# A fused transformer layer: three float32r passes for the first products, and attention's rare products in 32-column tiles

**Trace summary.** How to read it: one execution, slowest core, us unless ns; L and a number is a source line. 1 busy time by engine, 2 the same in 40 slices (tenths; PEclk the granted TensorE clock), 3 DMA queues, 4 the chain that set the end, 5 groups by cost and what they waited for, 6 DMA issues and landing times.

```text
span 2353.8 us, 75860 instructions
## 1 busy us (share of the span) xinstructions
PE 2233.9 (95%) x33120; PEld 1212.4 (52%) x33120; DVE 1605.3 (68%) x3223; ACT 1576.5 (67%) x3102; POOL 474.7 (20%) x1070
## 2 busy tenths in 40 slices
PE   5999999999985999999999999999999999999998
PEld 3565656565542455454545545455454545545443
DVE  6233333241544988888898888888888888888850
ACT  2334343433114788888888888888888888888887
POOL 2101111111001121221213222131222213223132
PEclk9999999999997999999999999999999999999998
DMA  5343464232114112111212222122221212211011
GB/s 185 119 132 113 128 132 145 95 101 67 55 39 84 34 41 45 39 44 35 63 36 61 54 43 63 34 63 50 47 53 44 63 35 62 53 43 45 3 58 37
DMA packets 99808, 155.46 MB, mean 66 GB/s; under 512 B 13122, under 2 KB 79828, under 8 KB 99476
## 3 DMA queue, kind: packets, MB, share of 16 engines
q1 hardware_dynamic: 96788, 149.68, 24.3%
q10 hardware_dynamic: 2688, 0.92, 0.2%
HBM read 98.72 MB, written 51.71 MB: 64 GB/s over the span
## 4 chain that ended last, share of the span: by engine, by line
PE 57%; DVE 9%; issue 2%; ACT 1%; DMA 1%; SPq 0%; POOL 0%; POOLq 0%; ACTq 0%
PE ring L188 18%; PE sc L971 18%; PE pv L999 17%; DVE ring L201 6%; DVE mx L199 2%; PE sc L1014 2%; PE sc L1030 1%; ACT pr L910 1%; DVE mx L201 1%; DMA wo<-in_b 1%; PE sc L1022 0%; SPq L213 0%; DVE negm L1056 0%; PE sc L1007 0%; SPq L234 0%
## 5 line engine op out<-in xcount | busy, mean ns | idle before, releaser
L910 ACT ACTIVATE pr<-sc 128x512 f32<-128x512 f32 (+3 forms) x2560 | 1282.9, 535 | 229.8 <-PE sc L971 176.1
L201 DVE CUSTOM_DVE_ANT_0 ring<-ring,mask 128x640 f32<-128x640 f32 (+2 forms) x976 | 864.5, 913 | 103.0 <-PE ring L188 92.2
L971 PE MATMUL sc<-qs,ks 99*32 99x512 bf16 (+3 forms) x10240 | 880.8, 349 | 35.3 <-DMA wo<-in_b 30.9
L188 PE MATMUL ring<-ks,qs 96*32 96x512 bf16 (+3 forms) x10576 | 673.5, 336 | 31.3 <-DVE mx L201 25.7
L999 PE MATMUL pv<-pr,vq 128*17 128x256 f32 (+1 forms) x9216 | 671.3, 367 | 6.2 <-issue 4.5
L199 DVE TENSOR_REDUCE mx<-ring 128x1 f32<-128x768 f32 (+3 forms) x496 | 475.3, 958 | 126.1 <-PE ring L188 122.6
L971 PEld LDWEIGHTS sc<-qs,ks 99*32 99x32 bf16 x10240 | 272.9, 95 | 316.4 <-issue 52.9
L188 PEld LDWEIGHTS ring<-ks,qs 96*32 96x32 bf16 x10576 | 251.8, 96 | 321.7 <-DVE mx L201 111.2
L847 POOL TENSOR_SCALAR_AFFINE_SELECT pr<-pr 128x256 f32<-128x256 f32 x512 | 205.0, 406 | 871.9 <-ACT pr L910 869.7
L999 PEld LDWEIGHTS pv<-pr,vq 128*17 128x17 f32 x9216 | 246.5, 98 | 151.5 <-issue 20.2
L573 PE MATMUL psH<-xnT,eff 128*128 128x512 f32 x512 | 232.4, 603 | 8.7 <-ACT g L499 8.7
(11 more groups left out here) (77 smaller groups left out, 1077.0 us busy)
## 6 DMA issues: line engine op xcount, KB each, us to landing
qk_scr<-parts SPq DMA_DIRECT2D x64, 384.0 KB, 3.2
qs<-qk_scr SPq DMA_DIRECT2D x96, 256.0 KB, 4.1
ks<-qk_scr SPq DMA_DIRECT2D x96, 256.0 KB, 4.1
v_scr<-vp SPq DMA_DIRECT2D x64, 136.0 KB, 2.8
vq<-v_scr SPq DMA_DIRECT2D x16, 544.0 KB, 3.7
x_in<-in_x SPq DMA_DIRECT2D x16, 512.0 KB, 3.9
y<-in_x SPq DMA_DIRECT2D x16, 512.0 KB, 4.4
y_scr<-y SPq DMA_DIRECT2D x16, 512.0 KB, 2.9
```

Of the source, the lines that this page charges most:

```text
L188: ins = pe.matmul(pair[r:r + COLS, at + k1:at + k1 + w], q[0:KROWS, h, t * P + r:t * P + r + COLS], k[0:KROWS, h, k0 + k1:k0 + k1 + w], st ...
L201: ins = nc.vector.tensor_tensor_reduce(out=piece, in0=piece, in1=mask[:, MW - keys:MW], scale=1.0, scalar=NEG, op0=ALU.add, op1=ALU.max, a ...
L910: nc.scalar.activation(pr[h // 2][probs(n, s)][:, h % 2, q0:], sc[i % 3][:, q0:], ACT.Exp).then_inc(sc_done, 1)
L971: ins = pe.matmul(to[r:r + COLS, q0:], k[:, h, j * P + r:j * P + r + COLS], q[:, h, c * CH + q0:(c + 1) * CH], start=True, stop=True)
```

**Starting point.**

| what | before |
|---|---|
| time, median of 3 runs | 2353.41 us (2348.85 to 2356.43) |
| the profiled execution's own time | 2355.62 us |
| its span | 2353.8 us |
| TensorE busy | 2233.9 us (95%) |
| VectorE / ScalarE / GpSimd busy | 1605.3 / 1576.5 / 474.7 us |
| TensorE busy in 115 to 210 us | 94.20 of 95.00 us, granted clock 1.00 |
| TensorE busy in 700 to 800 us | 66.56 of 100.00 us, granted clock 0.83 |
| VectorE and ScalarE busy in 115 to 210 us | 38.23 and 31.69 us |

**Reference program.**

```python
B, S, D, H = 4, 2048, 256, 16; DH = 16        # HID = 1024, all float32
xn = layernorm(x)
Q, K, V = xn @ WQ + bQ, xn @ WK + bK, xn @ WV + bV     # 16 heads of 16
A = softmax(where(causal, Q K^T / sqrt(DH), -1e5))
attn = einsum('bhsd,de->bse', A V, WO) + H * bO
h = xn @ W1^T + scale * (xn @ m1[b]^T) + b1            # m1, m2: products of 16 rows of xn of batch b
ffn = gelu(h) @ W2^T + scale * (gelu(h) @ m2[b]^T) + b2
out = x + attn + ffn
```

**Change tried.** In the front, the hidden products and those of queries and keys take float32r operands: weights and turned chunk are each kept as a high part (a copy rounded to float32r) and a low part (the rest), and a product is high x high + high x low + low x high, accumulated in PSUM. The value projection and the second feed-forward product stay float32, from a turned chunk (`xnT`) that has one buffer now in place of three. ScalarE makes the high parts, VectorE the low ones. `add_rows` is cut in two, `own_hidden` and `own_output`, one slot later; `qk32` takes the place of `rest`.

In attention, transposes become products with the identity in tiles of 32 columns, the four parts of a chunk's sum are turned into four quarters of the partitions by one group, and the output weights stand four times in a zeroed `wo`, one copy at each quarter. The wait for the output weights moves from the start of TensorE's list to `heads_out`.

```diff
-        xnT = sb("xnT", [P, XT, KD, CH])
+        xnT = sb("xnT", [P, KD, CH])
+        xh = sb("xh", [P, XT, KD, CH], F32R)
+        xl = sb("xl", [P, XT, KD, CH], F32R)
...
                 def load_own(b):
+                    if b >= 1:
+                        sp.wait_ge(eff1_ready, b)
+                    sp.dma_start(eff1[:], W1T.rearrange("(c p) h -> p c h", p=P)).then_inc(own1_loaded, 16)
                     if b >= 2:
                         sp.wait_ge(y_made, 2 * CB * (b - 1))
-                    sp.dma_start(eff1[b % 2][:], W1T.rearrange("(c p) h -> p c h", p=P)).then_inc(own_loaded[b % 2], 16)
-                    sp.dma_start(eff2[b % 2][:], W2T.rearrange("(c p) o -> p c o", p=P)).then_inc(own_loaded[b % 2], 16)
+                    sp.dma_start(eff2[b % 2][:], W2T.rearrange("(c p) o -> p c o", p=P)).then_inc(own2_loaded[b % 2], 16)
...
+                def high_weights():
+                    nc.scalar.activation(wh[:], w_sb[:, 0:2], ACT.Identity).then_inc(wh_ready, 1)
+
+                def high_own(b):
+                    act.wait_ge(rows1_ready, b + 1)
+                    if b >= 1:
+                        act.wait_ge(h_ready, HT * CB * b)
+                    nc.scalar.activation(eh[:], eff1[:], ACT.Identity).then_inc(eh_ready, 1)
...
+                    if m >= 1:
+                        act.wait_ge(v_ready, 2 * m)
+                        act.wait_ge(xl_ready, m)
+                    if m % CB == 1:
+                        act.wait_ge(odd_ready, m // CB + 1)
+                    nc.scalar.activation(xh[:, m % XT], psT[:], ACT.Identity)
+                    nc.scalar.activation(xnT[:], psT[:], ACT.Identity).then_inc(xnT_ready, 1)
 
                 def out(m):
...
+                def in_parts(to, high, low, u):
+
+                    terms = [(w[:, d], xs[:, u, d]) for d in range(KD) for w, xs in ((high, xh), (high, xl), (low, xh))]
+                    for k, (w, xs) in enumerate(terms):
+                        ins = pe.matmul(to, w, xs, start=k == 0, stop=k == len(terms) - 1)
+                    return ins
+
                 def projections(m):
                     u = m % XT
                     if m == 0:
                         pe.wait_ge(w_loaded, 16 * W_DMAS)
+                        pe.wait_ge(wl_ready, 1)
                     pe.wait_ge(xnT_ready, m + 1)
+                    pe.wait_ge(xl_ready, m + 1)
                     for k in range(4):
                         if 4 * m + k >= 2:
                             pe.wait_ge(qk_out, 4 * m + k - 1)
-                        for d in range(KD):
-                            ins = pe.matmul(psQK[:, k % 2], w_sb[:, k // 2, d, (k % 2) * P:(k % 2 + 1) * P], xnT[:, u, d],
-                                            start=d == 0, stop=d == KD - 1)
+                        at = slice((k % 2) * P, (k % 2 + 1) * P)
+                        ins = in_parts(psQK[:, k % 2], wh[:, k // 2, :, at], wl[:, k // 2, :, at], u)
...
-                            pe.wait_ge(eff1_ready, KD * (b + 1))
-                        for d in range(KD):
-                            ins = pe.matmul(psH[k % 2][:], eff1[b % 2][:, d, k * P:(k + 1) * P], xnT[:, u, d], start=d == 0, stop=d == KD - 1)
-                        ins.then_inc(h_ready, 1)
+                            pe.wait_ge(eff1_ready, b + 1)
+                        at = slice(k * P, (k + 1) * P)
+                        in_parts(psH[k % 2][:], eh[:, :, at], el[:, :, at], u).then_inc(h_ready, 1)
...
+                def low_weights():
+                    dve.wait_ge(wh_ready, 1)
+                    nc.vector.tensor_tensor(wl[:], w_sb[:, 0:2], wh[:], ALU.subtract).then_inc(wl_ready, 1)
+
+                def low_turned(m):
+                    dve.wait_ge(xnT_ready, m + 1)
+                    if m >= XT:
+                        dve.wait_ge(h_ready, HT * (m - XT + 1))
+                    nc.vector.tensor_tensor(xl[:, m % XT], xnT[:], xh[:, m % XT], ALU.subtract).then_inc(xl_ready, 1)
+
+                def own_hidden(b):
+
+                    dve.wait_ge(own1_loaded, 16 * (b + 1))
                     dve.wait_ge(even_loaded, 16 * (b + 1))
                     dve.wait_ge(odd_ready, b + 1)
                     for c in range(KD):
                         for i in range(RANKS):
                             at = slice(D * i, D * (i + 1))
-                            ins = nc.vector.scalar_tensor_tensor(w1[:, c, at], even[:, i], odd[:, c, i:i + 1], w1[:, c, at], ALU.mult, ALU.add)
-                        ins.then_inc(eff1_ready, 1)
+                            ins = nc.vector.scalar_tensor_tensor(eff1[:, c, at], even[:, i], odd[:, c, i:i + 1], eff1[:, c, at], ALU.mult, ALU.add)
+                    ins.then_inc(rows1_ready, 1)
+                    dve.wait_ge(eh_ready, b + 1)
+                    if b >= 1:
+                        dve.wait_ge(h_ready, HT * CB * b)
+                    nc.vector.tensor_tensor(el[:], eff1[:], eh[:], ALU.subtract).then_inc(eff1_ready, 1)
+
+                def own_output(b):
+                    w2 = eff2[b % 2]
+                    dve.wait_ge(own2_loaded[b % 2], 16 * (b // 2 + 1))
...
+                    if i == -1:
+                        low_weights()
                     if i + 1 < NCH and i >= LAG:
                         inverse(i + 1)
                     if 0 <= i < NCH:
                         split(i)
+                    if 0 <= i < NCH and i % CB == 1:
+                        own_hidden(i // CB)
                     if 0 <= i - LAG:
                         finish(i - LAG)
-                    if 0 <= i < NCH and i % CB == 0:
-                        add_rows(i // CB)
+                    if 0 <= i < NCH and i % CB == 1:
+                        own_output(i // CB)
+                    if i + 1 < NCH:
+                        low_turned(i + 1)
 
 
 def attend(nc, shared, weights, qk_scr, v_scr, m_scr, y_scr, out):
@@ -744,9 +803,9 @@
         zn = sb("zn", [P, TT, GH, DH])
...
-        zs = [sb(f"zs{v}", [P, KT, ZR]) for v in range(2)]
-        zT = sb("zT", [ZR, CH])
-        wo = sb("wo", [ZR, D])
+        zs = [sb(f"zs{v}", [P, KT, COLS]) for v in range(2)]
+        zT = sb("zT", [P, P])
+        wo = sb("wo", [P, TT, D])
...
+                sp.wait_ge(wo_cleared, 1)
+                for t in range(TT):
+
+                    r = COLS * t
+                    sp.dma_start(wo[r:r + DH, t], WO).then_inc(wo_loaded, 16)
+                    sp.dma_start(wo[r + DH:r + DH + 1, t], bO.rearrange("(a n) -> a n", a=1)).then_inc(wo_loaded, 16)
+                    sp.dma_start(wo[r + DH + 1:r + DH + 2, t], b2.rearrange("(a n) -> a n", a=1)).then_inc(wo_loaded, 16)
...
+                nc.gpsimd.memset(wo[:], 0.0).then_inc(wo_cleared, 1)
+                for v in range(2):
+                    nc.gpsimd.memset(zs[v][:], 0.0).then_inc(zs_cleared, 1)
+                pool.wait_ge(zs_cleared, 2)
...
-                    pe.transpose(to[:, 0:P], negm[:], ident[:]).then_inc(sc_ready, 1)
+                    for r in range(0, GH * KT, COLS):
+                        ins = pe.matmul(to[r:r + COLS, 0:P], negm[:, r:r + COLS], ident[:], start=True, stop=True)
+                    ins.then_inc(sc_ready, 1)
 
                 def turn_values(n, c):
                     g = CB * n + c
                     to = score_bank(("z", n, c))
                     pe.wait_ge(zt_done, g + 1)
                     for t in range(TT):
-                        ins = pe.transpose(to[:, t * P:(t + 1) * P], zt[g % 2][:, t * P:(t + 1) * P], ident[:])
+                        for r in range(0, P, COLS):
+
+                            ins = pe.matmul(to[r:r + COLS, GH * VW * t:GH * VW * (t + 1)], zt[g % 2][:, t * P + r:t * P + r + COLS], used,
+                                            start=True, stop=True)
                     ins.then_inc(sc_ready, 1)
 
                 def turn_sum(m):
@@ -1019,21 +1094,21 @@
                     to = score_bank(("sum", m))
                     pe.wait_ge(z_added, CB * (QB * b + QB - 1) + c + 1)
                     for t in range(TT):
-                        ins = pe.transpose(to[0:ZR, t * P:(t + 1) * P], zs[b % 2][:, TT * c + t], ident[:])
+                        ins = pe.matmul(to[COLS * t:COLS * (t + 1), 0:P], zs[b % 2][:, TT * c + t], ident[:], start=True, stop=True)
                     ins.then_inc(sc_ready, 1)
 
                 def heads_out(m, half):
                     to = score_bank(("out", m, half))
                     pe.wait_ge(sc_done, SC["sum", m] + 1)
+                    pe.wait_ge(wo_loaded, 16 * 3 * TT)
                     for t in range(2):
-                        at = P * (2 * half + t)
-                        ins = pe.matmul(to[:, D * t:D * (t + 1)], zT[:, at:at + P], wo[:], start=True, stop=True)
+                        for r in range(0, P, COLS):
+                            ins = pe.matmul(to[r:r + COLS, D * t:D * (t + 1)], zT[:, r:r + COLS], wo[:, 2 * half + t], start=True, stop=True)
```

(56 more changed lines are left out.)

**Effect.** New time over old: 0.9639, so faster.

The changed kernel takes 2267.3 us (median, 2265.53 to 2269.93), the kernel before 2352.1 us beside it. The ratio is 0.9639, 95% interval 0.962 to 0.9659: 85 us less, between 80 and 89.

The account below looks back on a forecast made before the run. TensorE was taken to bound both front and attention; 59 us less in the front, 27 at attention's start and 5 from tiles sum to 91, so 2262 us, between 2232 and 2300.

Parts of the forecast that it names:

- Float32r streams about one column per cycle: Front, hidden and query/key products: if float32r streams one column per cycle, three passes cost 0.65 us against 0.86 before.
- The strongest way to the other side: Front: float32r passes at float32's rate, 0.43 us each, 161 us more against 32 saved, about 2480 us; slower had chance 0.10.
- A product costs 0.65 us, 384 of them save 81 us: Front, 256 hidden and 128 query/key products: three passes of 0.22 us, about 0.21 us less each, 81 us less.
- Its first figure for a product before, 0.91 us: Front: each old product shows as two records and was priced at 232.4/256 = 0.91 us.
- 22 us come back: Front: ScalarE's second chunk copy, 1.08 us, delays the first GELU; TensorE idles some 1.4 us more in 16 slots.
- The idle 30.9 us for the output weights go, 27 us with the clock: Attention's start: the wait moves to the first output product, 24 us less, plus some 3 for the clock.
- nothing new would bind but clearing buffers and the first values: Attention's start, wait moved: GpSimd's buffer clearing and the first values' load then bind, leaving 24 us less.
- the 3 us that the forecast counted for the clock: Attention's start: some 3 us less since the clock need not recover from idling.
- Tiles for the rare products save 5 us: Attention: 32-column tiles save array changes around some 140 groups of products but need more instructions; 5 us less, an estimate.
- 59 against 45: Front as a whole: 81 us saved by shorter products, 22 given back by TensorE's waits, 59 us less.

**Why the prediction was right, and where its steps missed.**

The forecast was 2262 us (2232 to 2300), and the kernel took 2267.3. The outcome has three causes, and the largest is the front's shorter products, 45 of the 85 us. Put into the kernel before one after the other, moving the wait for the output weights alone brought 23 us (19 to 28), the changed front on top of it 45, and the 32-column tiles on top of both 16 by the ratios, 19 by medians; but for rounding these are the 85 us measured together. Two more runs check this. With the passes put back to float32 and all copies kept, the kernel took 2319.4 us, 49 us more by the ratios and 52 by medians. With only the tiles put into the kernel before, it gained 25 us (21 to 29); why this is more than the 16 to 19 us on top of the others is not shown, and the uncertainty of the latter, some 7 us, covers most of it.

- **Float32r streams about one column per cycle, so three passes beat two float32 records: right.** The strongest way to the other side, a pass as dear as a float32 record, did not come: passes start 0.229 us apart, float32 records 0.429.
- **A product costs 0.65 us, 384 of them save 81 us: the mechanism right, the term too large.** Three passes took 0.69 us, not 0.65, and the saving is 0.858 - 0.687 = 0.171 us each, 66 us. The forecast took its distance for float32r from bf16 tiles and from 256-column float32 records. (Its first figure for a product before, 0.91 us, was busy time by count; the sum rightly used 0.86.) Passes cut to 256 columns started 0.118 us apart: the columns set the distance, not the weight loads.
- **22 us come back, as ScalarE's second copy of the turned chunk makes TensorE wait 1.4 us more in each of 16 slots: the sum near, its parts not, which is luck.** TensorE's idle time from 15 us to the front's end rose from 25.1 to 45.8 us, 20.6 more. But the wait for GELU, which TensorE needs before it may write a bank of the hidden product again, grew by 0.87 us in 13 slots, and a wait of 3.5 us at the first one went: 8.7 us became 16.6. With the passes back at float32 and both copies kept it was 0.59 us a slot where it was 0.40 before and 1.27 in the changed kernel, so the second copy makes 0.19 us of the growth and the shorter passes the other 0.68. The rest came once each, where the forecast had nothing: 9.3 us for the low parts of batch 0's own weights, 6.4 for the first chunk's low part and 3.8 at the first projection, against some 8 us of waits of the kernel before that are gone.
- **The idle 30.9 us for the output weights go, 27 us with the clock: half right.** The gap before the first score shrank by 27.1 us. What failed is the step that nothing new would bind but clearing buffers and the first values. The wait had hidden the loads of group 1. Now TensorE works beside them and stops for 3.19 and 2.66 us, at two places 256 of its instructions apart, with a 16.4 KB block of instructions under way in each stop. Its granted clock, 0.86 from the first score to the first turn of values before, is 0.77 there now, so the 3 us that the forecast counted for the clock did not come, and 9.6 us are given back in this stretch. Spreading those loads over later steps left two stops of 0.27 and 1.05 us in their place and made the kernel 6 us faster by medians.
- **Tiles for the rare products save 5 us: wrong, by a factor of three to five.** This is the step that failed most. The forecast set the instructions, which grow from 4 records to 32 at a turn of values, against an unmeasured change of the array's form. TensorE's path through a turn of values fell from 0.69 to 0.47 us, 64 times (14 us), through a sum by 0.39 us, 16 times (6 us), through two output products from 1.05 to 0.86 us, 32 times (6 us), and through a turn of maxima from 0.38 to 0.17 us, 31 times (6 us). Of these 32 us the times show 16 to 25; what took the rest was not traced. The trace before could have warned of it: a turn of values took 0.69 us of TensorE's path, and four transposes in a row take 0.44 in the front, so 64 turns alone spent 16 us on more than their transposes.

The total came out within 6 us because the misses had both signs: some 14 us too much in the front (59 against 45), 4 too much at the wait (27 against 23), 11 to 14 too little in the tiles (5 against 16 to 19).

**What to carry to other kernels.**

Price a pipelined instruction by the distance between starts on its own path, with the neighbours that it will have; that goes for a rare operation too, whose cost is what the common ones around it lose. When a wait is taken away, ask what ran in its shadow: a burst of loads that nobody felt becomes contention for whatever runs in that time, instruction fetch included. Where TensorE makes several passes into one bank, first look for the engine that frees the bank; a faster product shows its lateness at once.

**What the runs showed of the hardware that was not expected.**

- TensorE stopped at block boundaries of its own instructions, 256 products and weight loads apart, while a dozen loads of 256 KB and one of 544 KB, issued at once, were under way: for 3.19 and 2.66 us in the changed kernel, 2.99 and 0.86 us with the wait alone moved, 0.27 and 1.05 us where the same loads were spread out.
- A float32r pass streams at 0.229 us for 512 columns and 0.118 us for 256, at a granted clock of 1.00 (2.4 GHz, at which 512 columns at one per cycle are 0.213 us): about 7% and 11% over one column per cycle. What takes the rest was not tried.
- Weight loads of 128x128 float32r, whose records are 0.19 us long, start every 0.118 us: such a record's length is no lower bound on the distance of passes.
- Thirty-two records of four-tile groups (0.47 us) are cheaper on TensorE's path than four whole-array transposes between tiled products (0.69 us), though the same four take 0.44 us among whole-array products.
- The granted clock of the same instructions was 0.83 and 0.79 in two stretches of 10 us of one execution and 1.00 in another of the same front, worth 6 us at its end; in both executions TensorE had waited for VectorE, for up to 1.00 us at a time, in between its products there.
